# Eight token dot products of the first batch on GpSimd and ScalarE, and a new order of the weights' splits

## The diff under test

Four of the 16 agent dots and four of the 16 logit dots of the first batch leave VectorE. For them GpSimd multiplies two tiles at a time with a copy of the row in SBUF, and ScalarE sums each tile. TensorE takes the helped agent tiles later in its sum. The calls of `low` and `high` from piece 5 on stand later: pieces 6 and 7 after the first group's scatters and pieces 8 and 9 after the second's; `token_shift(1)` stands one `low` earlier. TensorE's run of 70 idle-time matmuls becomes 24, and the first batch's spread of sums stands ahead of most of the second batch's weighted sum. The new semaphores' declarations are cut.

```diff
@@ -211,6 +211,8 @@
 
         xthif, xtlof = (w[:].rearrange("p k t -> p (k t)") for w in (xthi, xtlo))
         hthif, htlof = (w[:].rearrange("p m t -> p (m t)") for w in (hthi, htlo))
+        help_row = [mix[:, 3, C:2 * C], row0[:]]
+        help_prod = [x2[1][:, 2 * n:2 * n + 2, 0:C] for n in range(2)]
         bxhi, bxlo = ([w[:, n * 2 * C:(n + 1) * 2 * C] for n in range(2)] for w in (xthif, xtlof))
         bhhi = [hthif[:, n * 4 * P:(n + 1) * 4 * P].rearrange("p (b k t) -> p b k t", b=2, k=2) for n in range(2)]
         bhlo = [htlof[:, n * 2 * P:(n + 1) * 2 * P].rearrange("p (b t) -> p b t", b=2) for n in range(2)]
...
@@ -302,6 +305,15 @@
         DOTS = ([("agent", 0, t) for t in range(TB)] + [("agent", 1, t) for t in range(EARLY)]
                 + [("logit", 0, t) for t in range(TB)] + [("agent", 1, t) for t in range(EARLY, TB)]
                 + [("logit", 1, t) for t in range(TB)])
+
+        HELPED = [("agent", 0, 2), ("agent", 0, 3), ("agent", 0, 6), ("agent", 0, 7),
+                  ("logit", 0, 0), ("logit", 0, 1), ("logit", 0, 2), ("logit", 0, 3)]
+        DOTS = [dot for dot in DOTS if dot not in HELPED]
+        AGENTS = [t for t in range(TB) if t not in (2, 3, 6, 7)]
+        AGENTS = AGENTS[0:8] + [2, 3] + AGENTS[8:TB - 4] + [6, 7]
+
+        def help_at(kind, b, t):
+            return 1 + HELPED.index((kind, b, t))
 
         def dot_at(kind, b, t):
             return 1 + DOTS.index((kind, b, t))
@@ -511,6 +523,8 @@
             def token_shift(b):
 
                 pool.wait_ge(s_dot, dot_at("agent", b, TB - 1))
+                if b == 0:
+                    pool.wait_ge(s_help, help_at("agent", 0, 7))
                 pool.tensor_tensor(tok2[:, b, :], agent[:, b, :], agent[:, b, :], ALU.subtract).then_inc(s_tsh, 1)
 
             def token_softmax(b):
@@ -526,24 +540,33 @@
                 pool.wait_ge(s_vareps, g + 1)
                 pool.tensor_tensor(rough[:, tiles], vareps[:, tiles], half[:, 0:G], ALU.pow).then_inc(s_newton[0], 1)
 
+            def dot_products(n):
+
+                pool.wait_ge(s_help_row, n + 1)
+                for h in range(2):
+                    first = HELPED[4 * n + 2 * h][2]
+                    pool.wait_ge(s_x[first // G], 16)
+                    pool.tensor_tensor(help_prod[h], xs[:, first:first + 2, :],
+                                       help_row[n].unsqueeze(1).broadcast_to([P, 2, C]), ALU.mult).then_inc(s_help_prod, 1)
+
+            dot_products(0)
             token_shift(0)
             token_softmax(0)
+            dot_products(1)
             low(0)
             pool.wait_ge(s_ghi, 1)
             pool.tensor_tensor(gate[:, :, 1, :], gatef[:], gate[:, :, 0, :].bitcast(F32), ALU.subtract).then_inc(s_glo, 1)
             low(1)
+            token_shift(1)
             low(2)
-            token_shift(1)
-            low(3)
-            low(4)
             rough_rstd(0)
             pool.wait_ge(s_first[1], 2)
             token_softmax(1)
-            low(5)
+            low(3)
             rough_rstd(1)
             pool.wait_ge(s_rs, 4)
-            low(6)
-            low(7)
+            low(4)
+            low(5)
 
             for q in range(NG):
                 pool.wait_ge(s_slot, q + 1)
@@ -556,8 +579,9 @@
                             x2[q % 2][:, t, :], None).then_inc(s_sc[q % 2], 16)
                 if q == 0:
                     rough_rstd(2)
-                    low(8)
-                    low(9)
+                if q < 2:
+                    low(6 + 2 * q)
+                    low(7 + 2 * q)
 
             results = rows_out[0:DUMMY].rearrange("(k b p j) c -> k b p j c", k=K, b=B, p=P)
 
@@ -640,8 +664,21 @@
                         act.activation(squares[:, t % 2], xs[:, t, :], ACT.Square, bias=nmean[:, t:t + 1],
                                        accum_out=square[:, t:t + 1]).then_inc(s_sq, 1)
 
+            def dot_sums(n, dst):
+
+                for at in range(4 * n, 4 * n + 4):
+                    act.wait_ge(s_help_prod, at // 2 + 1)
+                    if at >= 2:
+                        act.wait_ge(s_help, at - 1)
+                    t = HELPED[at][2]
+                    act.activation(squares[:, at % 2], help_prod[at // 2 % 2][:, at % 2], ACT.Copy,
+                                   accum_out=dst[:, 0, t:t + 1]).then_inc(s_help, 1)
+
+            act.wait_ge(s_zero, 1)
+            dot_sums(0, agent)
             token_exp(0)
             channel_exp(0)
+            dot_sums(1, lv)
             high(0)
             act.wait_ge(s_gate, 16)
             act.activation(gate[:, :, 0, :], gatef[:], ACT.Copy).then_inc(s_ghi, 1)
@@ -653,7 +690,6 @@
             high(4)
             statistics(0, 2)
             channel_exp(1)
-            high(5)
 
             def normalise(g):
 
@@ -690,14 +726,13 @@
                 act.activation(x2[0][:, t, 0:C], xs[:, t, :], ACT.Identity, bias=minus[:, t:t + 1],
                                scale=rstd[:, t:t + 1]).then_inc(s_first[0], 1)
             rows_hi(0)
-            high(6)
+            high(5)
             statistics(1)
-            high(7)
             act.preload_act_table(ACT.Silu)
             for g in range(NG):
-                if g == 1:
-                    high(8)
-                    high(9)
+                if 1 <= g <= 2:
+                    high(4 + 2 * g)
+                    high(5 + 2 * g)
                 silu(g, 0)
                 hidden_hi(g, 0)
                 silu(g, 1)
@@ -801,12 +836,17 @@
             def weighted_sum(bank, b, tiles, kind=None):
 
 
-                for t in tiles:
-                    if kind:
+                tiles = list(tiles)
+                for at, t in enumerate(tiles):
+                    if (kind, b, t) in HELPED:
+                        pe.wait_ge(s_help, help_at(kind, b, t))
+                    elif kind:
                         pe.wait_ge(s_dot, dot_at(kind, b, t))
                     q = slice(t % 4 * 32, t % 4 * 32 + 32)
-                    mm = pe.matmul(bank[q, 0:C], padded[:, b, t, :], xs[:, b * TB + t, :], start=(t < 4),
-                                   stop=(t >= TB - 4))
+                    whole = len(tiles) == TB
+                    mm = pe.matmul(bank[q, 0:C], padded[:, b, t, :], xs[:, b * TB + t, :],
+                                   start=all(u % 4 != t % 4 for u in tiles[:at]) if whole else t < 4,
+                                   stop=all(u % 4 != t % 4 for u in tiles[at + 1:]) if whole else t >= TB - 4)
                 return mm
 
             def rows_to_columns(at, rows):
@@ -868,20 +908,21 @@
                 for _ in range(n):
                     pe.matmul(bank[:, 0:P], onesb[:], onesb[:], start=True, stop=True)
 
-            weighted_sum(banks[1], 0, range(TB), "agent").then_inc(s_pe[0], 1)
+            weighted_sum(banks[1], 0, AGENTS, "agent").then_inc(s_pe[0], 1)
             channel_logits(0)
             token_column(0)
             token_row(0)
             weighted_sum(banks[2], 1, range(0, EARLY), "agent")
             pe.wait_ge(s_set, 1)
-            warm(70, banks[1])
+            warm(24, banks[1])
             token_maxima(0)
             warm(6, banks[1])
             token_max(0)
             warm(10, banks[1])
             token_sums(0)
-            weighted_sum(banks[2], 1, range(EARLY, TB), "agent").then_inc(s_pe[1], 1)
+            weighted_sum(banks[2], 1, range(EARLY, EARLY + 3), "agent")
             spread_token_sums(0, banks[3][:, 0:C])
+            weighted_sum(banks[2], 1, range(EARLY + 3, TB), "agent").then_inc(s_pe[1], 1)
             value(0, banks[6][:, 0:C])
             warm(24, banks[1])
             channel_logits(1)
@@ -1084,6 +1125,8 @@
 
 
                 for t in tiles:
+                    if (kind, b, t) in HELPED:
+                        continue
                     tile = b * TB + t
                     vec.wait_ge(s_x[tile // G], 16)
                     nth = dot_at(kind, b, t)
@@ -1122,6 +1165,8 @@
 
             def lane_max(b):
                 vec.wait_ge(s_dot, dot_at("logit", b, TB - 1))
+                if b == 0:
+                    vec.wait_ge(s_help, len(HELPED))
                 vec.tensor_reduce(small[:, b, 2:3], lv[:, b, :], AX.X, ALU.max).then_inc(s_dve[b], 1)
 
             def token_max(b):
@@ -1178,6 +1223,7 @@
 
             vec.wait_ge(s_zero, 1)
             vec.wait_ge(s_apsum, 1)
+            vec.tensor_copy(help_row[0], banks[0][:, 0:C]).then_inc(s_help_row, 1)
             agents(0, range(TB))
             sums_row(0)
             sums_spread(0)
@@ -1189,6 +1235,8 @@
             agents(1, range(6, 7))
             channel_spread(0)
             agents(1, range(7, EARLY))
+            vec.wait_ge(s_pe[0], pe_at("r"))
+            vec.tensor_copy(help_row[1], token_bank[0][:, 0:C]).then_inc(s_help_row, 1)
             token_logits(0, range(TB))
             lane_max(0)
             agents(1, range(EARLY, EARLY + 2))
@@ -1197,8 +1245,8 @@
             token_shift(0)
```

(3 more changed lines are left out.)

## What the kernel has to compute

```python
qkv = jnp.einsum('bnc,dc->bnd', x, w_qkv)
...
agent = jnp.einsum('bnc,c->bn', q, w_conv1)
agent_attn = jax.nn.softmax(jnp.einsum('bn,bnc->bc', agent * scale, k), axis=-1)
agent_v = jax.nn.softmax(jnp.einsum('bc,bnc->bn', agent_attn, v), axis=-1)
agent_v = jnp.einsum('bn,bnc->bc', agent_v, v)
agent_tok = jax.nn.softmax(agent[:, :, None], axis=-1)
...
x = _layernorm(x + _L0_attn_ref(x, L0_attn_w_qkv, L0_attn_w_conv1), axis=-1)
x = _layernorm(x + _L0_ffn_ref(x, ...), axis=-1)   # 8 experts, 2 per token, and a shared one
```

## The kernel as it stood

| | |
|---|---|
| median of 3 runs (lowest, highest) | 351.97 us (350.4, 354.6) |
| the profiled execution's own time, its span | 350.94 us, 349.1 us |
| busy, share of the span: TensorE | 312.2 us, 89% |
| VectorE | 262.0 us, 75% |
| ScalarE | 192.6 us, 55% |
| GpSimd | 197.5 us, 57% |
| chain that ended last: PE, DVE, ACT, DMA, POOL | 49%, 13%, 11%, 9%, 9% |
| all VectorE dots (L1092, x64) | 22.8 us busy, 4.9 us idle ahead of them |
| scatters to the experts (L554, x64) | 65.3 us busy, 41.7 us idle ahead of them |

### Its profile

The page is one execution under the profiler, slowest core; times in us unless marked ns, Lnnn a source line. Parts: engine busy times, 40 slices in busy tenths (PEclk is TensorE's granted clock), DMA queues, the critical chain, the costliest instruction groups (busy, mean ns, idle before and its releaser), DMA issues.

```text
span 349.1 us, 7811 instructions
## 1 busy us (share of the span) xinstructions
PE 312.2 (89%) x2241; PEld 281.2 (81%) x2241; DVE 262.0 (75%) x1037; ACT 192.6 (55%) x425; POOL 197.5 (57%) x223
## 2 busy tenths in 40 slices
PE   2889899969999999899998999999999999999700
PEld 1456788758898888788898999999999999999600
DVE  1885779876777888666577776676668997988776
ACT  1044787817455464546234566555655558868863
POOL 4049648786474747555372444444757685676530
PEclk9989999999999999999999999999999999999955
DMA  7968325501112122622144344444899898799667
GB/s 229 388 213 270 124 64 133 156 23 62 64 62 76 67 78 69 187 79 78 64 169 146 123 127 137 127 134 129 178 250 195 201 244 207 186 253 236 184 232 317
DMA packets 31384, 54.65 MB, mean 157 GB/s; under 512 B 4880, under 2 KB 22544, under 8 KB 31344
## 3 DMA queue, kind: packets, MB, share of 16 engines
q1 hardware_dynamic: 23136, 29.82, 28.1%
q0 software_dynamic: 8208, 24.32, 24.8%
HBM read 29.73 MB, written 24.40 MB: 155 GB/s over the span
## 4 chain that ended last, share of the span: by engine, by line
PE 49%; DVE 13%; ACT 11%; DMA 9%; POOL 9%; issue 7%; SPq 1%; DVEq 0%; ACTq 0%; POOLq 0%
PE bank L1047 19%; PE bank L1069 10%; POOL rows_in L554 6%; PE bank L931 5%; PE bank L1056 4%; PE bank L1016 4%; ACT x L666 4%; DMA rows_in<-x,slot 3%; ACT squares L640 3%; PE bank L808 2%; DMA stage<-rows_in 2%; ACT hthi L682 2%; DVE mix L1352 2%; POOL rough L527 2%; DMA rows_out<-stage,place 2%
## 5 line engine op out<-in xcount | busy, mean ns | idle before, releaser
L591 POOL DMA_INDIRECT rows_out<-stage,place x71 | 69.5, 979 | 62.7 <-ACT stage L758 47.1
L554 POOL DMA_INDIRECT rows_in<-x,slot x64 | 65.3, 1020 | 41.7 <-DVE slot L1267 25.1
L1047 PE MATMUL bank<-w1hi,xthi 128*128 x142 | 39.2, 357 | 1.1 <-DVE xs L1363 1.1
L741 ACT ACTIVATE stage<-bank 128x384 f32<-128x384 f32 (+1 forms) x36 | 17.5, 486 | 40.3 <-PE bank L1047 40.3
L758 ACT ACTIVATE stage<-bank,weight 128x256 f32<-128x256 f32 x71 | 29.7, 471 | 16.6 <-PE bank L1069 16.6
L1047 PE MATMUL bank<-w1lo,xthi 128*128 x142 | 36.3, 336 | 0.0
L1047 PE MATMUL bank<-w1hi,xtlo 128*128 x142 | 36.2, 336 | 0.0
L678 ACT ACTIVATE mix<-bank 128x512 f32<-128x512 f32 x24 | 14.2, 590 | 34.8 <-PE bank L931 34.8
L1369 DVE TENSOR_TENSOR xtlo<-bank,xthi 128x512 fp32r<-128x512 f32 (+1 forms) x36 | 24.3, 676 | 11.2 <-ACT xthi L686 10.9
L1496 DVE TENSOR_TENSOR stage<-bank,stage 128x384 f32<-128x384 f32 (+1 forms) x36 | 19.8, 550 | 15.7 <-ACT stage L741 15.5
L931 PE MATMUL bank<-xthi,ws1hi 128*128 128x512 f32 x96 | 31.3, 407 | 0.0
(11 more groups left out here) (242 smaller groups left out, 893.2 us busy)
## 6 DMA issues: line engine op xcount, KB each, us to landing
stage<-rows_in SPq DMA_DIRECT2D x71, 133.0 KB, 2.4
xs<-rows_out POOLq DMA_DIRECT2D x12, 512.0 KB, 6.5
xs<-x SPq DMA_DIRECT2D x8, 512.0 KB, 8.6
out<-xs SPq DMA_DIRECT2D x7, 512.0 KB, 5.2
stage<-w_t SPq DMA_DIRECT2D x8, 384.0 KB, 3.7
rows_in<-clear SPq DMA_DIRECT2D x16, 133.0 KB
rows_out<-stage,place POOLq DMA_INDIRECT x71, 3.2
stage<-w_t SPq DMA_DIRECT2D x2, 512.0 KB, 4.1
```

Of the source, the lines that this page charges most:

```text
L554: pool.indirect_dma_start(rows_in[0:E * CAP, :], bass.IndirectOffsetOnAxis(slot[:, q * G + t, k:k + 1], 0), x2[q % 2][:, t, :], None).then ...
L591: pool.indirect_dma_start(rows_out[:, :], bass.IndirectOffsetOnAxis(place[:, 2 * j + b:2 * j + b + 1], 0), by[j % 4][:, b * C:(b + 1) * C] ...
L741: act.activation(bsg[j % 2][:, 0:width(j)], bank_h[j % 2][:, 0:width(j), H:F], ACT.Silu).then_inc(s_bsg, 1)
L1047: mm = pe.matmul(bank_h[j % 2][:, b, 0:F], bx[j % 2][:, (2 * b + k) * P:(2 * b + k + 1) * P], w[:, bass.ds(e, 1), k, :], start=(a == 0), s ...
```

## On the chip

The kernel now needs 2.5% more time.

The changed kernel takes 361.64 us (median of 10 runs, 360.58 to 362.39), the kernel before 353.06 us beside it (10 runs, 350.14 to 355.04). The ratio is 1.0249, with a 95% interval of 1.0213 to 1.0285: slower by 8.6 us, where 2.4 us was forecast. The profiled execution took 361.04 us.

The account below looks back on a forecast made before the run. VectorE's dots were taken to set the pace in the attention before the first group, and the chain of waits to run through the third group's scatters; 351.97 + 1.4 + 1.0 = 354.4 us, range 350.0 to 357.3.

Parts of the forecast that it names:

- later statistics in the first group of 512 tokens: First group, on ScalarE behind the split that waited for its load: statistics at 37.4 instead of 36.02 us, plus 1.4 us.
- the second: Third group's scatters and the rough root behind four of them: start up to 1.7 us later, 1.0 counted as arriving.
- The first split behind the logit sums: Attention, ScalarE: helped logit sums end near 24.6 us, so the split that started at 20.87 starts 3.7 us later.
- The saved dots: Attention, VectorE: moving 4 of 16 saves 1.37 us on the agent dots and 0.95 us net on the logits.
- The softmax exponent: Attention, behind three splits: starts near 28.4 us, only 0.6 earlier; the full 2.3 us gain does not arrive there.
- The rival, 349.7 us: First group: loads let statistics follow the earlier logits, GpSimd slip absorbed; 2.3 us come off; no chance of its own given.

## Review

### Why the prediction was wrong

The prediction had the direction, plus 2.4 us, and missed the size by a factor of three and a half: it was plus 8.6 us, outside the range of 350.0 to 357.3. The sum had two terms, 1.4 us for later statistics in the first group of 512 tokens and 1.0 us for later scatters of the third. The step that failed is the second: it priced the moved low parts by GpSimd's time alone and put at nothing what they do to VectorE. Each low part is a subtraction on GpSimd that makes the low half of a piece of the weights, behind ScalarE's high half (the split).

The slowdown has two causes. In the traces of the two profiled executions 5.5 of the 9.0 us by which the fifth group's scatters come later arise where low parts hold up VectorE, and 3.7 arise ahead of them, behind the helped dots, up to 1.8 of these by chance (the last paragraph of this part says why); 0.2 is given back. Each cause alone also makes the kernel slower.

**The larger part in the traces, not in the prediction's sum: GpSimd's low parts hold up VectorE.** The change placed low parts where VectorE has steps with operands in SBUF. With the new order alone, and all dots left on VectorE, the kernel took 357.44 us beside 352.51: plus 4.9 us. The trace shows it in two places. In the first group two subtractions took 2.46 and 1.50 us beside low parts of 1536 columns, against 1.06 and 0.83 beside pieces of 256; that is 2.07 us, and the group's scatters lost 2.06. Later, ahead of the third group's scatters, four of five steps on four numbers per partition took 0.66 to 0.67 us each and the first 0.61, instead of 0.15 to 0.17, and one subtraction 1.31 instead of 0.68. When only two low parts were added to the kernel before at this place, it took 355.70 us, plus 3.2, with the same stretched steps. With powers of 128x4 there instead, nearly as long (5.97 us against 6.33) but with hardly any data, it took 354.13, plus 1.6, and the VectorE steps beside them were longer by 0.1 us at most. The forecast had looked at what the moved work takes from GpSimd's time, and not at what it does to its neighbour, though rows of the kernel before showed it: the same five steps took 0.66 to 0.71 us each from 71.8 us on, beside the low parts that stood there.

The Trainium skill states the mechanism, on its page "SBUF — State Buffer", section "Who interferes with whom": VectorE and GpSimd share one pair of SBUF ports, a VectorE instruction with two SBUF inputs contends with a GpSimd instruction that reads SBUF, and the one that comes second waits. For the low parts the traces agree: subtractions and products with both inputs in SBUF were stretched (0.16 to 0.67 us), dots with one input in PSUM kept their 0.41 us beside the same low parts. For the powers they do not: these read SBUF too and each lasts 1.0 us, and steps with both inputs in SBUF took 0.16 and 0.24 us beside them. The measurement decides: there the wait for the whole instruction did not occur.

**The late scatters.** The prediction took up to 1.7 us of lateness for the third group's scatters, since GpSimd had 5.9 us of low parts to make in 4.2 us of idle time, and let 1.0 arrive. Lateness alone, in the run with powers, was worth 1.4 us; the term was nearly right for what it counted. Measured in the changed kernel was 3.4 us, because it was VectorE that was late and GpSimd waited 1.32 us for it.

**The first split behind the logit sums.** The prediction said that the helped sums, ahead of ScalarE's first split, hold back the ring of buffers through which the weights are loaded, and the statistics by 1.4 us. The traces show this mechanism. The split started 4.3 us later (25.19 against 20.87) where 3.7 was forecast, the fifth split at 37.23 where 35.9 was forecast, the statistics 2.6 us later. How far the term of 1.4 was too small is not certain: profiled executions of kernels that are the same as before up to there had the statistics at 35.58, 36.02 and 37.79 us, the changed kernel at 38.62. TensorE, idle for 2.81 and 0.75 us meanwhile, then worked at a granted clock of 0.73 for 6 us, and 1.1 us more was lost up to the second group's inverse root; that was not in the sum. With the helped dots alone, in the old order, the kernel took 359.16 us beside 352.51, plus 6.6 us where this cause was priced at 1.4. In the trace of its fastest execution the first group's scatters are 5.1 us late (64.73 against 59.66) and the later ones no more than that; where the slower executions lose the rest stays open. With the sums moved behind two splits the variance came at 37.83 us instead of 41.23 and the clock stayed at 1.00; the kernel took 359.50 us, in runs too far apart to call that a gain of the total.

**The saved dots.** The prediction let 1.37 us arrive at the end of the first weighted sum. Nothing arrived there: VectorE waited 0.53 and 0.48 us for loads of x that it now reached too early, and TensorE's sum, with two helped tiles at its end, was over at 14.13 us, against 13.97. The logits of the second pass did come earlier, VectorE's maximum by 1.40 us (27.43 against 28.83). The softmax exponent behind it came only 0.25 us earlier (28.77 against 29.02), since three splits stood ahead of it, as forecast, and the additions 0.6 earlier; the statistics then stood behind the fifth split. The rival, 349.7 us, rested on the earlier logits reaching the statistics and on the slip being absorbed; neither was so.

The parts do not add up to the whole, and need not: the order alone is plus 4.9, the dots alone plus 6.6, both together plus 8.6, since the new order puts two low parts fewer ahead of the first group's variance (with the dots alone GpSimd was busy with them until 42.3 us). The traces of the two profiled executions put 2.6 and 1.1 us of the change ahead of the second group's inverse root, 2.1 in the first group and 3.4 ahead of the third group's scatters, with 0.2 given back: 9.0 of the 10.1 us by which their spans differ (349.1 and 359.2). The last 1.1 lies behind and was not followed. The kernel before has executions that differ by up to 5 us, and its profiled one was among the shorter. Two kernels that are the same as before up to there had the variance at 38.51 and 40.43 us, so of the 2.6 us ahead of the first group's variance the change's own share lies between 0.8 and 2.7.

### What to carry to other kernels

Work moved to GpSimd can cost twice: its own time, and the time for which it holds up VectorE's steps that read only SBUF. So place it beside VectorE work with an operand in PSUM, or cut it into shorter instructions (with the first group's low parts in pieces of 512 columns in place of 1536, 0.4 us of 2.1 came back), and look for a short step that has grown (0.16 to 0.67 us) before blaming the queue it stands in. Helping an engine pays only if what comes behind it can start sooner: in the first pass here loads and TensorE's sum took the whole saving. What is set ahead of the head of a ring of buffers is paid for at its tail, where the loads come.

### What the runs showed of the hardware

A VectorE step on four numbers per partition takes about as long as one piece of the low part beside it: 0.66 to 0.71 us in place of 0.15 to 0.17, for pieces of 0.73 us, five times in a row in the kernel before, and so on average one step gets through per piece. This held for the step with one input and a constant (0.17 to 0.67 us) as for those with two. GpSimd's powers didn't do that, though each keeps the engine for 1.0 us and also reads and writes SBUF: a subtraction of 128x512 beside them took 0.68 us, its usual time. So what counts in these runs is not that GpSimd is busy, but with what; whether the powers hold the ports only while they move their few numbers was not tried.
